# One batch's first normalisation: from ScalarE into VectorE's masked sum, its offset at the output

## The diff under test

For batch 0, `normed1(0)` is gone. `add_masked0` computes x*sc1 + masked in two VectorE instructions, one for each half, from SBUF alone. The offset bi1 of batch 0 is added in `residual2(0)`, which becomes two VectorE instructions (ps_y + bi1) + x1. The semaphore `norm1_done` counts one less, and `up(0, 0)` no longer waits for `base_ready`.

In the routing, `chosen` is gone. `exc` becomes (rest <= LOWEST) * ex in one instruction, still between the sum and the reciprocal, and waits for a semaphore `rest_ready` that `route_a` raises; `route_a` no longer waits for the replacement to finish.

Several calls change their place in the lists: on GpSimd `make_routing_consts`, `norm1(1)` and `find_hits(2)`; on ScalarE `upper_gate`, `copy_scores(2)` and `upper_down(1)`; on VectorE `gate_values(2, 1)`; on TensorE three `keep_warm` counts: 7 to 6, 5 to 7, 4 to 3.

```diff
--- before.py
+++ after.py
@@ -159,7 +159,6 @@
         ex = sb("ex", [P, T, E])
         exs = sb("exs", [P, T])
         exr = sb("exr", [P, T])
-        chosen = sb("chosen", [P, T, E])
         exc = sb("exc", [P, T, E])
         th = sb("th", [P, T, E])
         th_below = sb("th_below", [P, T, E])
@@ -184,7 +183,6 @@
         ps_qk = [ps_h[0], ps_h[1], ps_u[0], ps_a]
         ps_first = [ps_c, ps_y]
         ps_sim = [None, ps_b, ps_h[0], ps_h[1]]
-        ps_ln = ps_u[0]
 
         ctx0_in = sem("ctx0_in")
         ctx_in = sem("ctx_in")
@@ -256,6 +254,7 @@
         logits_ready = sem("logits_ready")
         lgx_ready = sem("lgx_ready")
         lgd_ready = sem("lgd_ready")
+        rest_ready = sem("rest_ready")
         th_ready = sem("th_ready")
         exp_ready = sem("exp_ready")
         comb_ready = sem("comb_ready")
@@ -425,7 +424,7 @@
                 nc.gpsimd.tensor_tensor(hit[:, :], not_over[:, :], not_under[:, :], ALU.mult).then_inc(hit_ready, 1)
 
             def add_masked(b):
-                pool.wait_ge(norm1_done, b + 1)
+                pool.wait_ge(norm1_done, b)
                 pool.wait_ge(masked_ready, T * (b + 1))
                 pool.wait_ge(checked, b + 1)
                 nc.gpsimd.tensor_tensor(base[:, :, :], ln1[:, :, :], masked[:, :, :],
@@ -496,13 +495,13 @@
             spans0()
             norm1(0)
             lower_up(0, 0)
+            make_routing_consts()
             find_hits(0)
             steps(1)
+            norm1(1)
             lower_down(0)
-            norm1(1)
             lower_gate()
             norm2(0)
-            make_routing_consts()
             find_hits(1)
             lower_up(0, 1)
             lower_up(2, 0)
@@ -514,8 +513,8 @@
             lower_up(4, 1)
             norm1(2)
             gate(0, 1)
+            find_hits(2)
             gate(0, 2)
-            find_hits(2)
             gate(0, 3)
             steps(3)
             add_masked(2)
@@ -608,13 +607,10 @@
             def normed1(b):
 
                 act.wait_ge(scale1_ready, b + 1)
-                if b == 0:
-                    act.wait_ge(qk_copied, 5)
                 if b >= 2:
                     act.wait_ge(base_ready, b)
                 for t in range(T):
-                    dst = ps_ln[:, t * N:(t + 1) * N] if b == 0 else ln1[:, t, :]
-                    last = nc.scalar.activation(dst, x_sb[:, b, t, :], ACT.Identity, bias=bi1[b][:, t:t + 1],
+                    last = nc.scalar.activation(ln1[:, t, :], x_sb[:, b, t, :], ACT.Identity, bias=bi1[b][:, t:t + 1],
                                                 scale=sc1[b][:, t:t + 1])
                 last.then_inc(norm1_done, 1)
 
@@ -734,25 +730,24 @@
             tanh_gamma()
             lean_first()
             copy_qk(3)
-            upper_gate()
             lean_second()
             upper_up(0, 0)
             lean_last()
             copy_scores_summed()
             sigmoid(0)
             upper_down(0)
-            normed1(0)
             sigmoid(1)
             upper_up(0, 1)
+            upper_gate()
             upper_up(1, 0)
             upper_up(1, 1)
             first_balance(1)
             second_balance(1)
             last_pivot(1)
+            copy_scores(2)
+            upper_down(1)
             upper_up(2, 0)
             upper_up(2, 1)
-            copy_scores(2)
-            upper_down(1)
             upper_up(3, 0)
             high_z(0)
             copy_scores(3)
@@ -1041,10 +1036,12 @@
 
             def add_masked0():
 
-                dve.wait_ge(norm1_done, 1)
+                dve.wait_ge(scale1_ready, 1)
                 dve.wait_ge(masked_ready, T)
-                nc.vector.tensor_tensor(base[:, :, :], masked[:, :, :],
-                                        ps_ln[:, :].rearrange("p (t n) -> p t n", t=T), ALU.add).then_inc(base_ready, 1)
+                for t in range(T):
+                    last = nc.vector.scalar_tensor_tensor(base[:, t, :], x_sb[:, 0, t, :], sc1[0][:, t:t + 1],
+                                                          masked[:, t, :], ALU.mult, ALU.add)
+                last.then_inc(base_ready, 1)
 
             def residual1(b):
 
@@ -1089,8 +1086,7 @@
                 for t in range(T):
                     last = nc.vector.match_replace(out=rest[:, t, :], in_to_replace=take[:, t, :],
                                                    in_values=lgx[:, t, :], imm_value=LOWEST)
-                link(last)
-                link(nc.vector.tensor_tensor(chosen[:, :, :], lgx[:, :, 0:E], rest[:, :, 0:E], ALU.not_equal))
+                last.then_inc(rest_ready, 1)
 
             def route_b(b):
 
@@ -1102,7 +1098,9 @@
                 dve.wait_ge(exp_ready, b + 1)
                 nc.vector.tensor_reduce(exs[:, :], ex[:, :, :], axis=AXIS.X, op=ALU.add).then_inc(dve_self, 1)
                 done[0] += 1
-                nc.vector.tensor_tensor(exc[:, :, :], ex[:, :, :], chosen[:, :, :], ALU.mult)
+                dve.wait_ge(rest_ready, b + 1)
+                nc.vector.scalar_tensor_tensor(exc[:, :, :], rest[:, :, 0:E], LOWEST, ex[:, :, :],
+                                               ALU.is_le, ALU.mult)
                 dve.wait_ge(dve_self, done[0])
                 link(nc.vector.reciprocal(exr[:, :], exs[:, :]))
                 if b >= 1:
@@ -1143,6 +1141,11 @@
                 dve.wait_ge(down_done, index(b + 1, 0))
                 if b >= 2:
                     dve.wait_ge(out_done, 16 * (b - 1))
+                if b == 0:
+                    for t in range(T):
+                        nc.vector.scalar_tensor_tensor(fin[0][:, t, :], ps_y[:, t * D:(t + 1) * D], bi1[0][:, t:t + 1],
+                                                       x1[0][:, t, :], ALU.add, ALU.add).then_inc(fin_ready, 1)
+                    return
                 nc.vector.tensor_tensor(fin[b % 2][:, :, :], x1[b % 3][:, :, :],
                                         ps_y[:, :].rearrange("p (t d) -> p t d", t=T), ALU.add).then_inc(fin_ready, T)
 
@@ -1231,8 +1234,8 @@
             drop_above(3)
             take_near(3, 0)
             gate_values(2, 0)
+            gate_values(2, 1)
             take_near(3, 1)
-            gate_values(2, 1)
             low_g(1, 1)
             read_hits(3)
             low_g(1, 2)
@@ -1379,7 +1382,6 @@
                 if s == 0:
                     pe.wait_ge(zhi_ready, b + 1)
                 if i == 0:
-                    pe.wait_ge(base_ready, 1)
                     pe.wait_ge(tanh_ready, 3)
                 if i == 1:
                     pe.wait_ge(tanh_ready, 4)
@@ -1458,10 +1460,10 @@
             project(2)
             keep_warm(1)
             project(3)
-            keep_warm(7)
+            keep_warm(6)
             similar(1)
             similar(2)
-            keep_warm(5)
+            keep_warm(7)
             sum_hits(0)
             keep_warm(2)
             transpose_masked(0)
@@ -1471,7 +1473,7 @@
             sum_hits(1)
             keep_warm(1)
             transpose_z(0)
-            keep_warm(4)
+            keep_warm(3)
             up(0, 0)
             logits(0)
             keep_warm(1)
```

## The computation

```
x = x + (1 - g) * layernorm(x) + g * A       # attention, g = sigmoid(gamma_raw)
    # A = (M + M^T) / 2, M = sigmoid(sim) where sim is among the row's 76 largest, else 0
    # sim = Q K^T / 16, from the 64-wide context, 4 heads summed
y = layernorm(x)                             # second normalisation
x = x + shared(y) + sum over top-2 of 8 experts of p_e * expert_e(y)
    # p = softmax(y @ gate_w.T); expert = (silu(y w1) * (y w3)) w2, inner width 128
```

## The kernel as it stood

| | |
|---|---|
| Runs | 114.24, 116.1, 115.0 us |
| Profiled execution | 115.52 us, of which the span from first to last instruction is 113.7 us |
| TensorE matmul busy | 105.1 us, 92% of the span |
| VectorE busy | 86.5 us, 76% |
| GpSimd busy | 70.8 us, 62% |
| ScalarE busy | 62.3 us, 55% |
| Mean granted TensorE clock | 0.970 of full speed |
| Chain that ended last | PE 78%, POOL 8%, ACT 5%, DVE 4%, issue 3% of the span |
| HBM | 9.09 MB read, 1.08 MB written |

### Profiler output for the unedited kernel

One profiled execution on the slowest core, in us unless ns is written; L12 is line 12 of the kernel. 1 busy time (PEld: TensorE's weight loads), 2 busy tenths in 40 slices (PEclk: granted clock), 3 DMA queues, 4 the chain that ended last, 5 costly groups with the idle time before them and its releaser, 6 DMA issues.

```text
span 113.7 us, 2510 instructions
## 1 busy us (share of the span) xinstructions
PE 105.1 (92%) x816; PEld 102.4 (90%) x816; DVE 86.5 (76%) x278; ACT 62.3 (55%) x157; POOL 70.8 (62%) x141
## 2 busy tenths in 40 slices
PE   6999627989999997999999999999999999999990
PEld 6689517989999996999999999999999999999990
DVE  6569799699999789985928999939536989456531
ACT  4149999999688963549775209233512452035400
POOL 4028789885873997399998485498119442283700
PEclk9999995589999999999999999999999999999999
DMA  1699994000000910000007300020171103820002
GB/s 35 183 321 343 337 376 132 3 6 0 3 0 14 317 46 0 3 0 6 0 3 233 135 3 6 0 92 0 55 305 66 49 3 99 275 92 0 0 0 92
DMA packets 8158, 10.33 MB, mean 91 GB/s; under 512 B 1936, under 2 KB 6544, under 8 KB 8144
## 3 DMA queue, kind: packets, MB, share of 16 engines
q1 hardware_dynamic: 7776, 10.13, 27.0%
q10 hardware_dynamic: 368, 0.04, 0.2%
HBM read 9.09 MB, written 1.08 MB: 89 GB/s over the span
## 4 chain that ended last, share of the span: by engine, by line
PE 78%; POOL 8%; ACT 5%; DVE 4%; issue 3%; POOLq 0%
PE ps_h L1405 21%; PE ps_u L1405 21%; PE ps_y L1433 20%; PE ps_u L1277 4%; PE ps_a L1433 3%; PE ps_c L1351 3%; ACT qkT L578 2%; PE ps_b L1334 2%; DVE chosen L1093 1%; PE ps_a L1322 1%; PE ps_c L1293 1%; PE ps_h L1286 1%; PE ps_h L1371 1%; ACT scores L592 1%; POOL var L371 1%
## 5 line engine op out<-in xcount | busy, mean ns | idle before, releaser
L453 POOL TENSOR_TENSOR gc<-prod,weights 128x512 f32<-128x512 f32 x16 | 25.9, 1637 | 16.6 <-DMA weights<-gates 9.3
L703 ACT ACTIVATE sil<-ps_h 128x512 f32<-128x512 f32 (+1 forms) x20 | 10.9, 550 | 15.9 <-PE ps_h L1405 15.7
L714 ACT ACTIVATE g_hi<-gc 128x512 fp32r<-128x512 f32 x16 | 10.1, 629 | 17.0 <-POOL gc L453 17.0
L1433 PE MATMUL ps_y<-dn_hi,g_hi 128*128 128x256 f32 x63 | 17.9, 284 | 0.0
L1433 PE MATMUL ps_y<-dn_hi,g_lo 128*128 128x256 f32 x63 | 17.7, 281 | 0.0
L1433 PE MATMUL ps_y<-dn_lo,g_hi 128*128 128x256 f32 x63 | 17.7, 280 | 0.0
L1138 DVE TENSOR_TENSOR g_lo<-gc,g_hi 128x512 fp32r<-128x512 f32 x16 | 14.0, 872 | 3.2 <-ACT g_hi L714 3.2
L1405 PE MATMUL ps_h<-z_hi,up_hi 128*128 128x256 f32 x70 | 14.8, 292 | 0.7 <-DVE prod L1126 0.7
L1277 PE MATMUL ps_u<-ones 128*128 128x128 f32 x72 | 13.3, 335 | 1.0 <-POOL ones L458 1.0
L1405 PE MATMUL ps_h<-z_lo,up_hi 128*128 128x256 f32 x70 | 14.1, 282 | 0.0
L1405 PE MATMUL ps_u<-z_hi,up_hi 128*128 128x256 f32 x70 | 14.0, 281 | 0.0
(11 more groups left out here) (211 smaller groups left out, 256.5 us busy)
## 6 DMA issues: line engine op xcount, KB each, us to landing
weights<-gates SPq DMA_DIRECT2D x8, 512.0 KB, 4.8
x_sb<-in_x SPq DMA_DIRECT2D x4, 256.0 KB, 5.7
up_raw<-in_w1t SPq DMA_DIRECT2D x4, 256.0 KB, 5.9
up_raw<-in_w3t SPq DMA_DIRECT2D x4, 256.0 KB, 6.0
dn_raw<-in_w2t SPq DMA_DIRECT2D x4, 256.0 KB, 6.3
out_x<-fin SPq DMA_DIRECT2D x3, 256.0 KB, 2.1
out_x<-fin SPq DMA_DIRECT2D x2, 128.0 KB, 1.7
ctx_sb<-in_ctxT SPq DMA_DIRECT2D x1, 192.0 KB, 3.6
```

The source lines that it names most:

```text
L453: nc.gpsimd.tensor_tensor(gc[k % 2][:, :].rearrange("p (n t q) -> p n t q", n=2, t=T), prod[s][:, :].rearrange("p (n t q) -> p n t q", n=2 ...
L703: nc.scalar.activation(sil[i % 2][:, :w], ps_h[i % 2][:, :w], ACT.Silu).then_inc(silu_ready, 1)
L714: nc.scalar.activation(g_hi[s][:, :], src[:, :], ACT.Copy).then_inc(ghi0_ready if s == 0 else ghi_ready, 1)
L1433: last = nc.tensor.matmul(dst[:, t * D:(t + 1) * D], g[s][:, tok], w[:, e, :], start=(s == 0 and first and m == 0), stop=(s == SLOTS - 1 a ...
```

## Expected

TensorE, 92% busy, bounds the kernel: when it gets free of the front, plus one hole near 43 us, plus an unchanged queue. Gains 0.47 + 0.22 + 0.90 = 1.59 us take the median from 115.0 to 113.4 us, range 112.6 to 114.2.

## Measured

The kernel now needs 1.1% less time.

| | Median | Lowest to highest | Runs |
|---|---|---|---|
| Before, the three runs shown | 115.0 us | 114.24 to 116.1 | 3 |
| Before, with the three runs taken beside the changed kernel | 115.48 us | 114.24 to 116.1 | 6 |
| Changed | 113.47 us | 113.31 to 114.3 | 6 |

The ratio of changed to before is 0.9888, with an interval of 0.9842 to 0.9934: a gain of 0.7 to 1.6%. The forecast was 113.4 us. All 87 runs of the kernel before, taken beside this one and the experiments, have a median of 115.01 us, so the difference of the last two medians in the table, 2.0 us, overstates the gain.

A forecast was written before the change was run, and what follows sets the result against it.

The forecast's parts named there:

- The hole: TensorE's wait ending at 43.63 us, laid to `chosen` held beside GpSimd's gated product; removing the compare gains 0.90 us.
- The front: Work up to the first z_lo pass: 0.47 us at batch 1's flag sum plus 0.22 us for a dummy, 0.69 us.
- 0.10 us earlier: ScalarE's `upper_gate` moves behind batch 0's threshold work, so batch 0's masked scores and their transposes come 0.10 us earlier.
- one is 0.22 us: Behind the z transposes 3 dummy matmuls stand instead of 4; the one dropped gains 0.22 us.
- Gain there: 0.47 us: At batch 1's flag sum on TensorE: 0.37 us of waiting behind the 14 dummies plus 0.10 us from moving `upper_gate`.
- The scale-and-adds: VectorE's two for batch 0 take 0.88 us, the low end taken: 0.2 us over the old add.
- the high end: VectorE's scale-and-adds held once per GpSimd instruction of `norm1(1)`, 0.55 us; the total would be 113.8 us.
- The output: `residual2(0)` as two VectorE instructions reading PSUM: 0.1 us more, bound twice 0.44, TensorE needing it only at 74.5 us.
- Rival A: Hole near 43 us moves instead of closing: GpSimd's product holds `lgd` or `take`, 0.90 us stays, 114.3 us; chance 0.22.
- Rival B: Tail gives the gain back: last batch's slot 3 has 0.15 us margin for g_lo; 115.0 us; chance 0.12.
- about 0.2 us of waiting: GpSimd's `find_hits(2)`, now before its second gated product, waits this long for batch 2's count, ahead of products with slack.
- Rival C: TensorE's clock comes back later than 23.5 us, each us costing 0.5; at 27.5 the time is 115.4 us; chance 0.06.

The follow-up runs named there:

- e1: Only the routing change (no compare `chosen`, new `exc`) on the kernel before: median 114.13 us, ratio to before 0.989.
- e4: The changed kernel with the compare `chosen` put back, `exc` as before: median 115.56 us, ratio to before 1.0043.
- e2: Only the normalisation change on the kernel before (no `normed1(0)`, scale in the masked sum, offset at the output): median 115.16 us, ratio to before 0.9905.
- e3: Only the changed lists and dummy counts on the kernel before, arithmetic as before: median 115.94 us, ratio to before 1.0015.
- e7: The changed kernel with the two memsets (`make_routing_consts`) at the start of GpSimd's list: median 113.47 us.
- e9: The changed kernel with the dummy counts of before (7, 5, 4 instead of 6, 7, 3): median 113.89 us.
- e11: The changed kernel with z_lo earlier, `lower_gate` behind batch 1's flags, memsets at the start, and GpSimd's first gated product waiting for batch 1's replacement: median 113.32 us.
- e6: The changed kernel with GpSimd's first gated product ahead of `norm1(2)`: median 114.85 us, ratio to before 1.0004.
- e8: The changed kernel measured once more with no edit: median 113.83 us.
- e10: The changed kernel with batch 0's z_lo moved between the replacement and last maximum of batch 1's selection on VectorE: median 113.89 us.
- e12: e11 with batch 1's flag sum read and loaded into a register earlier: median 113.15 us, ratio to before 0.984.
- e5: The changed kernel with a guard: GpSimd's first gated product also waits for the replacement in batch 1's routing; median 113.52 us.

## Review

### Why the prediction was right, step by step

**The hole: right.** 0.90 us predicted, 0.90 measured from Z to U, 0.88 of it alone in e1 and all of it undone in e4. Another 0.07 us come right behind U: after its wait TensorE's next pair started 0.31 us later, without the wait 0.24.

**The front: right in direction, too large.** Predicted 0.69 us, of which 0.10 ahead of M and 0.59 behind it. Measured 0.33 from M to Z and nothing ahead of M. All of the 0.33 comes with the normalisation (0.35 in e2), none with the lists (0.01 in e3). Three terms:
- *"0.10 us earlier" for `upper_gate`.* The memsets moved in front of batch 0's flags ate it: VectorE's selection of batch 0 waits for those flags by way of TensorE's sum. I had taken the place for idle. It costs 0.1 us (e7).
- *"one is 0.22 us" for the dummy.* Worth nothing (e9). I had put z_lo at 25.8 to 26.4 us in the times of before, done 0.15 us before TensorE needs it. Counted from M it ran from 26.15 us there, 0.35 us later, because VectorE stood idle in front of z for 0.36 us:

```profile
16.90 0.88 DVE L1042 SCALAR_TENSOR_TENSOR base<-x_sb,sc,masked 128x256 f32<-128x256 f32 x2
...
20.55 0.48 DVE L895 TENSOR_SCALAR_CACHE_REDUCE ps_y<-scores,pivot 128x256 f32<-128x256 f32 x1
...
21.84 0.74 DVE L1060 TENSOR_SCALAR z<-x,mv,rs 128x256 f32<-128x256 f32 x2 [0.36 <-POOL rs L437]
...
25.39 0.67 DVE L1066 TENSOR_TENSOR z_lo<-ps_b,z_hi 128x512 fp32r<-128x512 f32 x1
```

  The cause is the holds on GpSimd. I had expected two of 0.55 us to become one; they moved to other instructions and became three, of 0.16 (`rs`, 0.88 us instead of 0.72), 0.18 (`c`, 0.48 instead of 0.30) and 0.53 us (`gate_r`). `gate_r`, before and then in the changed kernel:

```profile
21.52 0.23 POOL L365 TENSOR_TENSOR gate_r<-gate_sb,gate_r 128x16 fp32r<-128x16 f32 x1
```
```profile
18.07 0.48 POOL L374 TENSOR_SCALAR c<-rs,g_rest 128x2 f32<-128x2 f32 x1
...
19.95 0.76 POOL L364 TENSOR_TENSOR gate_r<-gate_sb,gate_r 128x16 fp32r<-128x16 f32 x1
```

  `gate_r` took 0.23 us before and 0.76 now, with VectorE's subtraction of two SBUF operands beside it. It stands in front of z's scale, and with it out of the way the wait for z was gone (e11). The front is then ended by scale, z, selection and z_lo, not by the flags and TensorE's dummies. VectorE idle before the count, which I had named as a sign, is indeed gone (20.55 us, no wait).
- *"Gain there: 0.47 us" at the flag sum.* 0.37 of it were behind M. Measured 6.90 instead of 7.50 us from M, 0.60, but it didn't set the end any more.

**The scale-and-adds: the low end was right.** They took 0.88 us for two, as long as their nearest pair in the earlier trace rows, with no hold. No run has them beside a long GpSimd instruction, so the high end wasn't tested. By the Trainium skill's page "SBUF — State Buffer", section "Who interferes with whom", such a hold was possible; here what was held beside them was GpSimd's `rs`, for 0.16 us, and the page's rule shows in `gate_r` above and in `kth_pick` in e6.

**The output: a little too small, and free.** The two instructions of `residual2(0)` were predicted at 0.1 us more than the one, and at twice 0.44 us at most. They took 0.48 and 0.47 us, 0.79 up to the next instruction against 0.60, so 0.19 more and above that bound. TensorE has no wait there.

**Rival A: the margin was thinner than said, and nothing was held.** 0.1 us between the end of `take` and the product was predicted. In the profile the product began 0.05 us behind the end of `lgd` and 0.03 ahead of the end of `take`, so that margin was gone, and neither was held; e7 and e8 show the same order, and in e9 and e10 the product came 0.28 and 0.32 us behind `take`. What rival A asks for, a product that starts before `lgd` or `take`, no profile shows, that of e6 included. That this execution came out well is partly luck. The guard changed no distance by more than 0.09 us, so it isn't needed in the runs seen.

**Rival B: a real mechanism, and missed where it counts.** I held it for a risk to the changed kernel. The profiles show it in e2, e3 and e4, where the compare is still there: 0.5 to 1.1 us in the tail. In the changed kernel the tail is even 0.12 us shorter. So *"three more compares of 0.2 us go from VectorE, off TensorE's path"* and *"about 0.2 us of waiting"* for `find_hits(2)` (0.33 in the changed kernel, 1.70 in e3) were right only because all parts came at once: by the medians the compare is worth 0.9 us in the kernel before and 2.0 us in the changed one.

**Rival C: not seen.** The clock was low for a shorter time in this execution, and the flag sum moved with it, but the front didn't: e8, with a mean granted clock of 0.970 against 0.985, has the same M to Z. In the profiles of e4 and e6 the clock didn't fall at all, it is 1.00 throughout, and M to Z is again 10.19 us. So in the changed front the slow stretch costs nothing, since TensorE waits for z_lo behind it; only e12, where z_lo stands earlier and TensorE doesn't wait for it, seems to have lost time to the slow clock.

The sum, 1.59 us, was close to 1.44 because 0.36 too much in the front (0.10 of it ahead of M) stood against 0.21 not foreseen behind it, 0.09 in the middle and 0.12 in the tail. That these nearly cancel is luck. The median agreed to 0.1 us, which is also luck: this kernel's medians repeat to no better than 0.36 us (113.47 and 113.83).

### What to carry to other kernels

Where two profiles differ at their start, measure between the same instructions, not from zero: in the changed kernel distances repeat to 0.02 us and totals to 1 us. Then check that the distances fit the other runs as well: a profile is one execution, and that of e4 was the slowest of 13. A small instruction of VectorE can be as long as the GpSimd instruction beside it, so its price is its place, and taking it away can be worth more in one arrangement of the other work than in another. Before a dummy, a memset or a wait is priced at its own length, follow the other queue that ends at the same point.

### What the runs showed of the hardware

- A 16-element instruction of VectorE took 1.57 us (`chosen`), 1.73 us (`kth_pick`) or 1.21 us (`ex`, 87.94 us in the changed kernel) beside a gated product of GpSimd, and 0.17 to 0.22 us alone. GpSimd's small instructions are held the same way: 0.76 us against 0.23 for `gate_r`.
- During a gated product the replacement (0.16 us) and a product with one input in PSUM (0.68 us) took no longer than alone.
- Reading a value written by VectorE into a register and acting on it took 0.94 us from the start of the write to the start of the next instruction (e10), of which 0.44 us was idle time, and all of it can be hidden (e12).
- The first score product took 1.19 us in the executions of before, e5 and e8 and 0.67 in the changed kernel's, and the time of the whole moves with it by up to 1 us. In e4's execution the long durations lasted until 9.7 us, and M came at 17.68 us. A projection in e4 and in the changed kernel:

```profile
8.44 1.06 PE L1288 MATMUL ps_u<-ctx_sb,wqk_sb 128*128 128x256 f32 x2
```
```profile
6.71 0.60 PE L1289 MATMUL ps_u<-ctx_sb,wqk_sb 128*128 128x256 f32 x2
```

  The clock column shows 1.00 there in all of them, so from it alone this can't be seen. What makes the products slow there, and why for a different time in each execution, stays open.
